# Joining the opening with linear attention and the router's logits with the routing, and moving normalisations to GpSimd

### What is the reference?

```python
x = x + LN(linear_attention(LN(x)))    # 16 heads; q, k = elu(.) + 1; kv = k^T v; out = q kv / (q sum(k))
x = x + LN(mixture_0(LN(x)))           # 8 experts of 512, top 2, one shared expert
x = x + LN(softmax_attention(LN(x)))   # 16 query heads, 4 key/value heads
x = x + LN(mixture_1(LN(x)))           # 8 experts of 192, top 2, shared expert of 384

# mixture 0:
logits = xt @ router_w.T + routing_bias
topk_p, topk_idx = top_k(sigmoid(logits), 2)
topk_p = topk_p / sum(topk_p)
# mixture 1:
scores = softmax(xf @ gate_w.T); top_vals, top_idx = top_k(scores, 2)      # not normalised again
# both: out = shared(x) + sum over the two chosen experts of weight * expert(x)
```

### What was edited?

The opening's block is gone: its loads, statistics and weight splitting stand in linear attention's lists. The first batch of x is loaded as two pieces of four tiles with the weights between them. The first four tiles are counted before the first normalisation, the next four behind the third; the three later batches are counted by VectorE two tiles at a time in slots 0 to 3 of the batch before theirs (`COUNTED_IN`), with the small operations in slot 3, and GpSimd takes their powers between the blanks' IOTAs. Logits and routing are one block, `routing`. GpSimd makes the 17 normalisations per mixture that VectorE made. The choice is made for the first 24 tiles before the last round, for 8 after it; the counts are f16 matmuls ordered by expert, the running sum is one scan of 256 in place of eight of 32, and the slots take fewer steps. The two token weights are made at the shared expert's start ahead of its first normalisation, the table of experts behind the third.

```diff
@@ linear_attention
+    PIECES = ((0, G), (G, TB)) + tuple((b * TB, (b + 1) * TB) for b in range(1, B))
+    COUNTED_IN = TB // 2
...
             def _(sp):
+                load_x(0)
+                for k in range(KD):
+                    sp.dma_start(given[:, k, :], w_dram[k * P:(k + 1) * P, :]).then_inc(w_in[k], 16)
+                load_x(1)
                 sp.dma_start(bias_q[:, :], bias_q_col).then_inc(s["bias_in"], 16)
                 sp.dma_start(bias_kv[:, :], bias_kv_row.to_broadcast([P, 2 * D])).then_inc(s["bias_in"], 16)
+                for n in range(2, len(PIECES)):
+                    load_x(n)
...
+                for n in range(2):
+                    powers(n)
...
                 for q in range(CHUNKS):
+                    if q % 3 == 2:
+                        powers(2 + q // 3)
...
+                    if b + 1 < B and w < COUNTED_IN:
+                        if w == 0:
+                            dve.wait_ge(x_in[b + 2], 16)
+                        for u in range(2):
+                            count((b + 1) * TB + 2 * w + u)
+                        if w == COUNTED_IN - 1:
+                            aggregate(b + 2)
...
@@ routing (before: router_logits and route)
             def _(pool):
+                def norm(g):
+                    ge(pool, s["turned"], g - BANKS + 1)
+                    for u in range(G if g == 0 else 1):
+                        i = g * G + u
+                        nc.gpsimd.tensor_scalar(xhat[g % BANKS][:, u, :], core.x[:, i, :], core.mean_var[:, i, 0:1],
+                                                core.rstd[:, i:i + 1], ALU.subtract, ALU.mult)\
+                            .then_inc(s["xhat_done"], 1)
...
+                for n, (first, last) in enumerate(((0, EARLY), (EARLY, T))):
+                    pe.wait_ge(s["both_done"], n + 1)
+                    nc.tensor.matmul(rank[:, :, first:last], before[:, :], both[:, :, first:last], start=True, stop=True)
+                    nc.tensor.matmul(total[:, :, first:last], all_ones[:, :], both[:, :, first:last], start=True,
+                                     stop=True).then_inc(s["counted"], 1)
...
             def _(dve):
-                for g in range(AHEAD):
-                    norm(g)
                 for g in range(NG):
-                    if g + AHEAD < NG:
-                        norm(g + AHEAD)
                     low(g)
...
+                choose(0, 0, EARLY)
                 keep(NG // ROUND - 1)
                 maxima(NG // ROUND - 1)
                 find(NG // ROUND - 1)
+                choose(1, EARLY, T)
...
+                then(nc.vector.tensor_tensor_scan(running[:, :, :].rearrange("p e t -> p (e t)"),
+                                                  going_on[:, :, :].rearrange("p e t -> p (e t)"),
+                                                  total_ps[:, 0:E * T], 0.0, ALU.mult, ALU.add))
...
@@ shared_expert
+                pool.wait_ge(ending.weighted, 1)
                 for i in range(n):
...
+                ending.vector_weights(dve)
                 for i in range(3):
                     norm(i)
+                ending.vector_experts(dve)
                 slots(dve, slot)
```

394 lines of the change are left out of this document (200 added, 194 removed).

### What does the profiler show before the change?

How to read it: one execution, slowest core, us unless ns; L and a number is a source line. 1 busy time by engine, 2 the same in 40 slices (tenths; PEclk the granted TensorE clock), 3 DMA queues, 4 the chain that set the end, 5 groups by cost and what they waited for, 6 DMA issues and landing times. The chain is left out here.

```text
span 1941.8 us, 42092 instructions
## 1 busy us (share of the span) xinstructions
PE 1629.4 (84%) x15122; PEld 935.5 (48%) x15122; DVE 1432.8 (74%) x2776; ACT 1092.0 (56%) x2216; POOL 422.2 (22%) x545
## 2 busy tenths in 40 slices
PE   3987469989999993667999999999997857999950
PEld 2775359966666661221222222222223647977730
DVE  5776877744444446869999999999981887756657
ACT  1444635533333333524999999999996454544422
POOL 3000236611221222220000000000000125834432
PEclk9997779999999996876999999999998968999975
DMA  6700025521111114421121121121003303444445
GB/s 248 286 1 6 1 91 168 170 63 61 59 58 60 60 37 147 121 89 50 39 62 44 40 62 41 44 60 40 19 18 110 106 1 100 143 127 124 130 135 168
DMA packets 113091, 164.47 MB, mean 85 GB/s; under 512 B 20278, under 2 KB 89788, under 8 KB 110588
## 3 DMA queue, kind: packets, MB, share of 16 engines
q1 hardware_dynamic: 97372, 117.85, 20.3%
q0 software_dynamic: 15520, 43.93, 6.0%
HBM read 89.07 MB, written 72.37 MB: 83 GB/s over the span
## 5 line engine op out<-in xcount | busy, mean ns | idle before, releaser
L1511 DVE TENSOR_REDUCE sa_row_max<-psum 128x1 f32<-128x1024 f32 x512 | 582.4, 1214 | 12.1 <-PE psum L1393 12.0
L1494 ACT ACTIVATE sa_probs<-psum 128x512 f32<-128x512 f32 x1024 | 549.8, 597 | 37.5 <-PE psum L1444 28.0
L1393 PE MATMUL psum<-v_k_max,v_q_stack 48*128 48x512 f16 x1024 | 301.3, 399 | 24.1 <-DVE sa_row_max L1511 16.2
L1424 PE MATMUL psum<-sa_probs,sa_v_now 128*32 128x256 f32 (+1 forms) x3840 | 321.2, 406 | 0.1
L1444 PE MATMUL psum<-v_q_stack,sa_k_main 49*128 49x512 f16 x1024 | 309.9, 385 | 1.7 <-ACT sa_probs L1494 1.4
L1988 PE MATMUL psum<-m0w_all,m0fx_xt_high 128*128 x568 | 192.7, 381 | 0.5 <-DVE m0fx_xt_low L1920 0.5
L1444 PEld LDWEIGHTS psum<-v_q_stack,sa_k_main 49*128 49x128 f16 x1024 | 64.8, 94 | 221.1 <-ACT sa_probs L1494 209.4
L1424 PEld LDWEIGHTS psum<-sa_probs,sa_v_now 128*32 128x32 f32 x3840 | 75.8, 108 | 190.0 <-issue 100.2
L1934 DVE TENSOR_TENSOR m0fx_ht_low<-psum,m0fx_ht_high 128x512 f16<-128x512 f32 x71 | 49.1, 692 | 134.4 <-ACT m0fx_ht_high L1902 134.4
L1317 POOL TENSOR_SCALAR sa_max_half<-sa_o_sb 128x128 f16<-128x128 f32 x32 | 9.2, 288 | 553.2 <-ACT sa_o_sb L1485 553.2
L1896 ACT ACTIVATE m0fx_gate<-psum 128x512 f32<-128x512 f32 x71 | 42.4, 597 | 152.3 <-PE psum L1988 152.3
(11 more groups left out here) (355 smaller groups left out, 3366.6 us busy)
## 6 DMA issues: line engine op xcount, KB each, us to landing
x_rows<-la_blank SPq DMA_DIRECT2D x18, 1032.0 KB, 8.8
v_q_stack<-q_scratch SPq DMA_DIRECT2D x192, 64.0 KB, 2.4
m0s_all<-x_rows SPq DMA_DIRECT2D x71, 129.0 KB, 2.0
m1fx_x_in<-x_rows SPq DMA_DIRECT2D x71, 129.0 KB, 2.1
m0fs_stage<-in_up SPq DMA_DIRECT2D x16, 512.0 KB, 4.1
m0g_got<-y_rows SPq DMA_DIRECT2D x32, 256.0 KB, 3.8
o_scratch<-sa_o_sb POOLq DMA_DIRECT2D x32, 256.0 KB, 2.5
wo_o_in<-o_scratch SPq DMA_DIRECT2D x32, 256.0 KB, 3.7
```

The costliest lines, as they stand in the source:

```text
L1393: nc.tensor.matmul(mx_ps[m % 2][:, half * 512:(half + 1) * 512], q_stack[h][side:side + ROWS, head, qt * P:(qt + 1) * P], k_max[side:side ...
L1424: last = nc.tensor.matmul(o_ps[32 * g:32 * g + 32, cols], v_now[:, kt, kv, :], probs[(GROUPS * step + g) % 16][:, cols], start=(kt == 0), ...
L1494: nc.scalar.activation(probs[at % 16][:, :], st_ps[bank_of(at)][:, :], ACT.Exp, scale=0.25 / (QK_SCALE * QK_SCALE)).then_inc(s["expd"], 1)
L1511: nc.vector.tensor_reduce(row_max[n % 2][:, at % QT, column:column + 1], mx_ps[m % 2][:, :], AX.X, ALU.max).then_inc(s["maxed"], 1)
```

### How fast was the old version?

| | us |
|---|---|
| median of 3 runs | 1946.88 |
| runs | 1940.11, 1946.88, 1947.62 |
| the profiled execution, its own time | 1943.56 |
| its span in the trace | 1941.8 |
| busy in the span: PE / DVE / ACT / POOL | 1629.4 / 1432.8 / 1092.0 / 422.2 |

### What did the forecast say?

It took the opening with TensorE idle, linear attention with TensorE busy, and VectorE-bound logits and routing as the bounds; -14.8 - 9.2 + 1.15 - 7.4 = -30.2 gave 1913.3 or 1916.7, predicted 1915, range 1903 to 1928.

### What happened to the run time?

The kernel now needs 1.1% less time.

The changed kernel took 1923.34 us (median of 4: 1921.61 to 1925.34) where the kernel before, on the same chip, took 1944.74 (4: 1940.11 to 1947.62): ratio 0.9893, 95% interval 0.9868 to 0.9917, so 21 us faster. Forecast were 30.2 less and 1915; the range of 1903 to 1928 holds it. The profiled executions have spans of 1921.9 and 1941.8: 19.9 us. Where the missing 10 us went was the question of the experiments.

The account below looks back on a forecast made before the run.

Parts of the forecast that it names:

- The opening: Start of kernel: first normalisation at 11.5 us against 29.78, first projection 4.2 behind at 15.7; -18.3, bounds -17.5 and -19.6.
- Linear attention: Statistics moved into its batches cost +3.5 us, bounds 0 and 10.4; with the opening -14.8.
- The batches' own terms: Linear attention: 0.6 us late in the first batch, 1.4 each in slot 3 of batches two and three.
- rival 3: Linear attention hides nothing of the added VectorE work: +7 us more, 1922; chance 0.09.
- the counting's 10.4 us: Linear attention: 24 BN_STATS at 0.34 and three sets of small operations at 0.76 added to VectorE.
- The logits: Both mixtures, normalisations moved to GpSimd: -1.6 us in the first, -1.0 in the second, bounds for each 0 and -4.
- the term for GpSimd's normalisation: Logits: 0.45 us per 128x256 f32 normalisation, taken by the copy; bounds 0.4 and 1.0, under a group's pace.
- rival 5: Logits: GpSimd's normalisation (d us) becomes the pace, costing 32 groups x (d - 1.07); 1975 at d = 3; chance 0.02.
- The prediction's sign of being wrong: Wrong if power waits past 13 us, logits' ScalarE or TensorE wait for GpSimd's xhat, or the scan exceeds 1.5 us.
- The estimate of 0.55 us: Logits: GpSimd's time per normalisation from about 2.6 cycles per element, still under the group's pace.
- Routing and shared expert: First mixture -9.2 us including the logits' -1.6, then +1.15 given back; second mixture -8.8 and +1.4, so -7.4.

Follow-up runs that it names:

- e2: Changed kernel with GpSimd's two blank-row memsets moved to the front of its linear-attention work, into idle time; 1922.10 us, ratio 0.9897.
- e10: Changed kernel plus TensorE products nobody reads, 36 ending each output projection and 8 before the logits, normalisations still on GpSimd; 1922.46 us, ratio 0.9896.
- e5: Changed kernel with GpSimd's logits normalisation split by group into other instruction forms (constants, mean alone, half width, product); timed once, 1923.22 us.
- e12: Changed kernel plus TensorE's unread products; from group 5 on three of four logits normalisations on GpSimd, the others on VectorE; 1912.00 us, ratio 0.9851.
- e4: Changed kernel with token weights and expert table computed at the end of routing again, not in the shared expert; 1928.46 us, ratio 0.9931.
- e9: Kernel before with only the new opening joined to linear attention, nothing else of the change; 1928.12 us, ratio 0.9924.
- e1: Changed kernel with the logits' first-tile normalisations back on VectorE in the old loop order; 1917.85 us, ratio 0.9873.
- e13: Changed kernel with GpSimd's blank memsets first and the input statistics spread over batches 0 and 1; 1916.54 us, ratio 0.9871.
- e16: Changed kernel with blank memsets first, statistics spread, logits normalisations shared between VectorE and GpSimd, no unread TensorE products; 1908.90 us, ratio 0.9829.
- e11: Changed kernel plus TensorE's unread products, with the logits' normalisations back on VectorE; 1917.49 us, ratio 0.9871.

### Why was the prediction right in sign and its gain 10 us too large?

Spans of the profiled executions, forecast beside measured:

| step | forecast | measured |
|---|---|---|
| opening, to the first projection | -18.3 | -20.7 |
| first projection to first output projection's rest | +3.5 | +10.9 |
| output projection | 0 | -0.6 |
| first mixture to point b (logits) | -1.6 | +2.7 |
| point b to the first `hidden` | -6.45 | -5.8 |
| to the second mixture | 0 | -3.0 |
| second mixture to point b | -1.0 | +1.5 |
| point b to `hidden` | -6.4 | -5.3 |
| rest | 0 | +0.4 |
| sum | -30.2 | -19.9 |

**The opening** went as the steps said, and better: the first four tiles were counted by 7.4 us, and GpSimd's scale and power took 1.85 us for 4 columns, not 2.5. The scale took 0.83 again, beside VectorE's subtraction at 8.14. But only half of the surplus is that. The prediction let the first projection follow the first normalisation by 4.2 us "as now"; it follows by 2.9 (10.37 to 13.29). In the kernel before, GpSimd's memsets of the blank rows were running when that first normalisation began at 29.78:

```profile
27.87 3.57 POOL L639 MEMSET la_blank<- 128x2064 f32 x2
```

The normalisation took 1.80 us of the 2.12 of its row and ended 0.14 us after them. The opening lost that delay, and linear attention got it back, larger.

**Linear attention** is the first step that failed, as a sum. The batches' own terms were right: 1.4 us each in slot 3 of two batches forecast, 1.55 and 1.08 found (29.70 and 29.07 in the profiles at a clock of 1.00, against 28.15 and 27.99). For batch 0 it had 0.6, and 1.35 was found (e2's 30.73, against 30.67 before less the 1.3 that the memsets took there). What the prediction left out:
- GpSimd's two memsets. The row of two normalisations that took 2.12 us together was the sign that I did not follow up. Now they meet the fourth normalisation, inside the batch. e2's batch 0 prices them at 3.4 us against the changed kernel's, 2.5 to 3.4 against the profiles of the same code there (33.22 to 34.15).
- The granted clock. TensorE's waits in slot 3 of batches 1 and 2 are as long in the changed kernel as in e10 (1.90 and 1.91 us), but in the one the clock then falls and in the other it does not:

```profile
52.00:57.00 5.00, 3.36 (x16) 2.09 (x14) 4.87 (x18) 1.75 (x5) 0.01 (x1) 1.00 0.00 0
57.00:62.00 5.00, 4.68 (x21) 4.00 (x22) 2.35 (x7) 1.03 (x3) 2.17 (x4) 0.67 0.43 178
```

```profile
52.00:57.00 5.00, 3.03 (x16) 2.18 (x16) 4.88 (x17) 1.00 (x3) 0.69 (x2) 1.00 0.00 0
57.00:62.00 5.00, 5.00 (x32) 4.33 (x31) 2.38 (x8) 2.26 (x5) 1.49 (x3) 1.00 0.58 238
```

  The first pair is the changed kernel, the second e10, whose linear attention is the same code. Each such fall costs 1.5 to 1.6 us (31.22 against 29.70, 30.67 against 29.07), and the changed kernel's profile had both. All profiles of this code sit on these levels: batch 1 at 29.7 with a clock of 1.00 or at 31.2 with 0.94 to 0.95, batch 2 at 29.1 or 30.7 likewise. What decides whether it falls is open.

Together: 3.4 for the memsets, 4.0 for the counts and 3.1 for the clock, with 0.4 behind the last batch, are the 10.9.

The sum matches rival 3 (+7 more), but by luck and not by its mechanism: 6.4 of the counting's 10.4 us were hidden, as forecast.

**The logits** are the second step that failed: the term for GpSimd's normalisation (d in rival 5) was 0.45 where it is 1.21. The bounds of 0.40 to 1.0 came from a copy, an operation of half the width and a small one, and did not hold it. The prediction's sign of being wrong is there: TensorE waits 18.5 us in all for xhat from GpSimd in the first mixture. Rival 5 is what happened in kind: 32 x (1.21 - 1.07) = +4.5 by its price, where the stages ended 4.3 and 2.5 us behind the forecast. Its price per group leaves out the start: seven normalisations stand ahead of the first scaling, so it comes at 12.05 instead of 7.66, after which the rounds are faster (4.4 and 4.3 us against 5.44). The estimate of 0.55 us from the Trainium skill's "GPSIMD Engine Reference" (section "Elementwise — side-by-side cycle accounting") is under the measured 1.21 too; the page gives its 2.6 cycles for `tensor_tensor`, and that form took 0.61 here (e5). The advice of that page's "Engine selection" to keep elementwise work off GpSimd was the better guide, though e12 shows a share of it paying.

**Routing and shared expert** came within 1.1 us of the forecast in each mixture, chain and give-back together; e4 shows that the move itself earns 3.1 us per mixture.

**Not explained:** the second mixture begins 3.0 us earlier than the first mixture's gain accounts for. It does not come from the logits and routing part. From the first `hidden` to the second mixture the instructions are the same in all kernels but those with the unread products; the stretch took 1301.65 us before, 1297.9 in e9, which has the code of before from there on, and 1296.9 to 1299.3 in the changed kernel, e1 to e5, e13 and e16. Why the profile of the kernel before stands above all others, and whether the joined opening has a part in it, is open; the mean granted clock was 0.94 or 0.95 in each. Without these 3.0 us the miss would have been 13. So part of the forecast's nearness is luck: an opening that gave more than forecast, partly for a reason that it had not seen, and this stretch made up for 5.4 us of what linear attention and the logits lost.

### What carries over to other kernels?

An engine's price for an instruction form that the trace does not hold is the first thing to measure; a copy or a half-width relative can be off by a factor of three. An instruction that takes several times its fellows' time in the trace of the kernel before is worth a look at what the other engines do beside it: moved, it can cost more. Where work is shared between two engines, keep the first items on the quick one and give the slow one a steady share: here, with TensorE's unread products in all three, point b came at 19.8 us with a share (e12), at 22.3 with all on VectorE (e11), and at 24.4 and 26.8 with all on GpSimd (e10). And when TensorE's feed has gaps, look at the granted clock of the stretch behind them before putting the lost time down to an instruction.

### What did the runs show of the hardware that I had not expected?

- GpSimd: `tensor_scalar` with two operations and per-partition operands on 128x256 f32 takes 1.21 us, VectorE 0.40; with constants 1.07; with one operation 0.92; a `tensor_tensor` product 0.61 (e5).
- Two GpSimd memsets of 128x2064 f32 (3.57 us), which read nothing, held the VectorE SBUF-to-SBUF normalisation that began beside them until they were done: 2.98 us instead of 0.40 in the changed kernel, 1.80 in the kernel before, ending 0.15 and 0.14 us after them, and 0.41 at most in e2, where they run earlier. VectorE's `la_k_map`, which has two SBUF inputs and started beside the same memsets, took its usual 0.43. GpSimd's own normalisations held nothing: VectorE's took 0.41 beside them. The Trainium skill's "SBUF — State Buffer", section "SBUF: two separate sides", has an exclusive lock between a GpSimd operation and a VectorE operation in a two-port mode. If VectorE's normalisation runs in such a mode, which no row here shows, the memsets agree with that and GpSimd's normalisations do not.
- At 1.2 GHz (a granted clock of 0.50) TensorE is the pace of a logits stage: in e2's first mixture the scalings of three rounds start at 12.05, 17.49 and 22.93, 1.36 us per group, with TensorE busy 5.50 of the 5.50 us from 224.40 to 229.90 (the first scaling to the second). The same code reached point b in 24.3 us at 0.78 in the second mixture, against 26.9.
